# Writing out a loop of 22 chunks on three of five engines, in a transformer tower with routed experts

## The chip, the cores and the metric

The kernel runs on one core of a Trainium2 chip. A core has five engines with instruction streams of their own: TensorE (PE), VectorE (DVE), ScalarE (ACT), GpSimd (POOL) and SyncE (SP), which only starts DMA transfers here. They wait for each other through semaphores. The metric is the device time of one execution in microseconds (us); less is better.

## The reference, cut to what matters

128 rows of 128 tokens become positions, positions pick rows of a table, and one transformer block runs over them. The part that matters here is the second half: a layer norm, a router that keeps 6 of 8 experts, the 8 experts and a shared one, and the residual.

```python
h = tok(x, weights)                                  # positions -> rows of the table
h = h + attn(layernorm(h), ...)
h = h + ffn(layernorm(h), router_w, w_gate, w_up, w_down, ws_gate, ws_up, ws_down)

scores = softmax(x @ router_w)
topk_w, topk_idx = top_k(scores, 6)
g, u = einsum('td,edf->etf', x, w_gate), einsum('td,edf->etf', x, w_up)
f_all = einsum('etf,efd->ted', silu(g) * u, w_down)
y = sum(take_along_axis(f_all, topk_idx) * topk_w)   # over the 6 experts
y = y + (silu(x @ ws_gate) * (x @ ws_up)) @ ws_down
```

## The kernel before

The program has two stages. The first, some 145 us, builds the positions, does the attention and leaves its result in one wide tile, `ctxT`. In column b of the tokens only some b + 2 positions can occur, so 8448 distinct rows are computed for 16384 tokens, and the output rows are gathered from them.

The second, the expert stage, walks these rows in 22 chunks of 384 rows (`NC`, `C`). A chunk does ten blocks `j`, one per expert and two for the shared one, two at a time in five steps `p`. For each block TensorE multiplies the normalised rows by the gate and up weights (`gate`, `up`, each product split in three matmuls, lines 512 to 514, high and low halves of both operands), ScalarE applies silu (line 780), VectorE multiplies silu by up (`hidden`, line 1032), ScalarE rounds the product to its high half (`hid_high`, line 785), GpSimd computes the low half (`hid_low`, line 1179), and TensorE multiplies both by the down weights (`down`). VectorE adds each down product, weighted by the router, to the chunk's rows (`add_experts`, lines 1044 and 1046, and line 1048 for the shared expert). The shared block of chunk c is added at the start of chunk c + 1. `down` for one piece waits until VectorE has added the piece two before it, since the two share a bank of PSUM.

Between these the engines prepare the next chunk: TensorE's `project`, `transpose_x` and `route`, VectorE's `residual`, `variance`, `normalise` and `x_low`, GpSimd's `fetch_rows`, `ctx_low` and `inverse_std`. At a chunk's start TensorE transposes the router's logits (`route_back`, line 564, three small matmuls) and VectorE does the softmax and the ranking, from the copy of line 991 on (`softmax_in`, `softmax_out`). GpSimd also starts the gathers of finished rows (line 1171) in the same queue as `hid_low`; SyncE stores chunks and writes output.

What each engine does in which order is written out by hand: every engine has a function `chunk(c, par)` whose instructions stand in the program's order, and waits on semaphores whose values follow from the chunk's number c. Nothing is scheduled by a planner. The function `all_chunks` calls `chunk` for chunk 0, then for two chunks a turn in a loop of ten turns over a register (line 349), then for chunk 21. In the loop c is a register, so the wait values and some addresses are computed by register instructions on the engine itself (in the order below they carry line 315, the helper that waits). All five engines use `all_chunks`.

Of the kernel before, what the change touches and what calls it, by code (L numbers as in the profile page):

```python
# [54 lines left out]
NC = ROWS // C  # L55
# [65 lines left out]
def tower(nc, x, table, consts, rows_of, w_qk, w_v, b_qk, b_v, b_o, w_ffn, out):  # L121
    ctx = ExitStack()
    with ctx:
# [222 lines left out]
        def all_chunks(eng, chunk):  # L346

            chunk(0, 0, first=True)
            with eng.Fori(0, STEPS) as i:
                chunk(2 * i + 1, 1)  # L350
                chunk(2 * i + 2, 0)
            chunk(NC - 1, 1, last=True)


        @block.sync
        def _(sp):
# [35 lines left out]
            def chunk(c, par, first=False, last=False):  # L392
                if not first:
                    store(c - 1, 1 - par)
                    write_out(c - 1, 1 - par, (c - 1) * WB, REST - (c - 1) * WB if last else WB)
            all_chunks(sp, chunk)
            store(NC - 1, 1)
            write_out(NC - 1, 1, REST, NB - REST)
# [8 lines left out]
        def _(pe):  # L407
# [231 lines left out]
            def chunk(c, par, first=False, last=False):  # L639
                nxt, npar = c + 1, 1 - par  # L640
                after(pe, xlo_done, 3 * (c + 1))
                for p in range(5):
# [29 lines left out]
                    if len(ahead) > 1 and not last:  # L672
                        ahead[1]()
                    back(2)
            all_chunks(pe, chunk)
            for t in range(CT):
                down(NC - 1, 1, 4, t)
# [3 lines left out]
        def _(act):  # L681
# [10 lines left out]
            for i in range(8):  # L692
                act.wait_ge(score_max, i + 1)
                for j in range(2):
                    h = 4 * (2 * (i // 4) + j) + i % 4
                    last = A(Es[:, h, :], bank[i][:, j * NPOS:(j + 1) * NPOS], ACT.Exp, bias=nmax[:, h:h + 1], scale=SCALE)
# [70 lines left out]
            def logits_out(c, par):  # L767
                after(act, router_ps, c + 1)
                A(logits_t, front_bank(c, par, 6)[0:2 * E, 0:C], ACT.Copy).then_inc(logits_sb, 1)
# [24 lines left out]
            def chunk(c, par, first=False, last=False):  # L794
# [14 lines left out]
                        x_high(c + 1, 1 - par, 1)  # L809
                if not last:  # L810
                    logits_out(c + 1, 1 - par)
            all_chunks(act, chunk)


        @block.vector
        def _(dve):
# [5 lines left out]
            for t in range(2):  # L822
                last = V.bn_stats(stats[:, t, :], t2[:, t, :])
            link(last)
            for t in range(2):
                last = V.bn_aggr(mv[:, t, :], stats[:, t, :])
# [99 lines left out]
            def normalise(c, par):  # L926
                after(dve, rstd_done, c + 1)
                after(dve, xT_ps, 3 * c)
                for t in range(CT):
                    V.tensor_scalar((xn_first if first_chunk(c) else xn)[:, t, :], acc[:, par, t, :], mv[:, t, 0:1], rstd[:, t:t + 1],  # L930
                                    ALU.subtract, ALU.mult).then_inc(xn_done, 1)
# [19 lines left out]
            for g in range(NG):  # L951
                dve.wait_ge(rden_ready, g + 1)
                for q in range(QUADS):
                    u = QUADS * g + q
                    dve.wait_ge(unit_ps, u + 1)
                    if q == 0 and g >= 2:
                        for k in range(K):
                            dve.wait_ge(tr_ps[k], sum(gg <= g - 2 for gg, _, _ in BATCHES))
                    V.tensor_tensor(
                        ctxn[:, g % 2, :, q * 4 * HD:(q + 1) * 4 * HD].rearrange("p b (h d) -> p h b d", h=4),  # L960
                        bank[4 + u % 2].rearrange("p (h b d) -> p h b d", h=4, b=GB),
                        rden[:, g % 2, q * 4 * GB:(q + 1) * 4 * GB].rearrange("p (h b) -> p h b", h=4).unsqueeze(3)
                        .to_broadcast([P, 4, GB, HD]), ALU.mult).then_inc(unit_norm, 1)
                    if q == 1 and g < NG - 1:
                        sums_inverse(g + 1)
                    elif q >= 2 and 2 * g + q - 2 < LOW_STEPS - 1:
                        weights_low(2 * g + q - 2)
                    if g == NG - 1 and q == 0:
                        residual(0, 0, 0)
                        residual(0, 0, 1)  # L970
                    if g == NG - 1 and q == 1:
                        residual(0, 0, 2)
                        variance(0)
                    if g == NG - 1 and q == 2:
                        normalise(0, 0)
# [75 lines left out]
            def chunk(c, par, first=False, last=False):  # L1051
                nxt, npar = c + 1, 1 - par
                for p in range(5):
# [32 lines left out]
                    back(2)  # L1086
                    if p == 2 and not last:
                        normalise(nxt, npar)
            all_chunks(dve, chunk)
            for t in range(CT):  # L1090
                add_experts(NC - 1, 1, 4, t)

# [2 lines left out]
        def _(pool):  # L1095
# [11 lines left out]
            for i in HOT_POOL:  # L1107
                w = hot_width(i)
                for b in range(GB * i, GB * (i + 1)):
                    last = G.tensor_scalar(onehot[:, b, 0:w], iota[:, 0:w], pos[:, b:b + 1], None, ALU.is_equal)  # L1110
                last.then_inc(hot_pool, 1)

            def fetch_rows(c, par):

                def step(t):
                    if t == 0:
                        after(pool, h2_done, 3 * (c - 1))
                        G.tensor_copy(table_idx[:, par, :], rows_sb[:, bass.ds(CT * c, CT)].bitcast(U32)).then_inc(idx_done, 1)  # L1118
                        after_alone(pool, idx_done, c + 1)
                    G.indirect_dma_start(out=(emb_first if first_chunk(c) else emb[:, par])[:, t, :], out_offset=None, in_=biased_dram[:, :],  # L1120
                                         in_offset=bass.IndirectOffsetOnAxis(ap=table_idx[:, par, t:t + 1], axis=0)
                                         ).then_inc(emb_in[par], 16)
                return step

            def inverse_std(c):
                after(pool, veps_done, c + 1)
                G.tensor_tensor(rstd, veps, minus_half, ALU.pow).then_inc(rstd_done, 1)

            def ctx_low(c):
                after(pool, ctxhi_done, c + 1)  # L1130
                G.tensor_tensor(ctx_lo[:, :, :], ctxT[:, :, bass.ds(c * C, C)], ctx_hi[:, :, :].bitcast(F32), ALU.subtract).then_inc(ctxlo_done, 1)  # L1131
# [5 lines left out]
            for g in range(NG):  # L1137
                after(pool, unit_ps, QUADS * (g - 1))
                for i in range(5, GB):
                    last = G.tensor_scalar(cv[:, g % 2, i, :], v, count[:, GB * g + i:GB * g + i + 1], None, ALU.mult)  # L1140
# [21 lines left out]
            def gather(m, par, b0, n):  # L1162

                def step(i):
                    if i == 0:
                        after(pool, gath_free[par], nth(m, par, 16) + 16)
                        G.tensor_copy(out_idx[:, par, 0:n], pos_row[:, bass.ds(b0, n)]).then_inc(gidx_done, 1)  # L1167
                        for s in (stored_a, stored_b):
                            after_alone(pool, s[par], nth(m, par, 16) + 16)
                        after_alone(pool, gidx_done, m + 1)  # L1170
                    G.indirect_dma_start(out=gath[:, par, i, :], out_offset=None, in_=rows_dram[:, :],  # L1171
                                         in_offset=bass.IndirectOffsetOnAxis(ap=out_idx[:, par, i:i + 1], axis=0)
                                         ).then_inc(gathered[par], 16)
                return step

            def hid_low(c, par, j):
                after(pool, hhi_done, 10 * c + j + 1)
                slot = (10 * par + j) % 4
                G.tensor_tensor(hid_lo[:, slot, :], hid[:, j % 2, :], hid_hi[:, slot, :].bitcast(F32), ALU.subtract).then_inc(hlo_done, 1)  # L1179

            def chunk(c, par, first=False, last=False):
                rows = fetch_rows(c + 2, par)
                n = 0 if first else REST - (c - 1) * WB if last else WB
                result = gather(c - 1, 1 - par, (c - 1) * WB, n)
                if not last:
                    ctx_low(c + 1)
                for j in range(FB):
                    hid_low(c, par, j)
                    if not last:
                        if j < CT:  # L1190
                            rows(j)
                        if j == 4:
                            inverse_std(c + 1)
                    if 3 <= j < 3 + n:
                        result(j - 3)
            all_chunks(pool, chunk)
            for i in range(NB - REST):
                gather(NC - 1, 1, REST, NB - REST)(i)
            for par in range(2):
# [45 lines left out]
```

## Time and profile before

| what | value |
|---|---|
| time, median of three runs | 975.65 us (974.91 to 976.23) |
| span of the profiled execution, first to last instruction | 970.4 us |
| mean granted TensorE clock, share of full speed | 0.989 |
| TensorE busy | 917.4 us, 95% |
| VectorE busy | 694.3 us, 72% |
| GpSimd busy | 564.7 us, 58% |
| ScalarE busy | 338.7 us, 35% |

The profile shows one execution. It gives the span of that execution, from its first to its last instruction, and not its time as the runs are timed; the median of the runs is 5.2 us above that span, which is what lies around it. The span is the profiled execution's own time as far as it is known. Busy time excludes what an engine's sequencer does alone: register instructions, branches and waits.

In the rows below, a line of the timeline has the start in us, the length in us, the engine, the line of the code, the operation, the tile written and the tiles read, shapes, and in brackets the idle time ahead with what ended it. "issue" as the releaser means that the engine waited for nothing that the profile shows.

### The profile page before, as it was taken

How to read it: one execution, taken by the hardware profiler on the slowest of the kernel's cores; microseconds unless marked ns; L12 is line 12 of the kernel's file. 1: busy time of each engine (PE TensorE's matmuls, PEld its weight loads, DVE VectorE, ACT ScalarE, POOL GpSimd, SP SyncE). 2: the span in 40 equal slices, each digit the busy share in tenths (PEclk: the TensorE clock that was granted, in tenths of full speed). 3: DMA queues.
4: the chain of work that ended last, by engine and by line, in shares of the span. 5: the costliest groups of instructions: out<-in, count | busy, mean ns of one | idle time of the engine just before them, and what ended most of it. 6: DMA issues, size and time to landing. Idle time of an engine off the chain costs nothing.

```text
span 970.4 us, 20548 instructions
## 1 busy us (share of the span) xinstructions
PE 917.4 (95%) x6380; PEld 882.5 (91%) x6380; DVE 694.3 (72%) x1671; ACT 338.7 (35%) x742; POOL 564.7 (58%) x602
## 2 busy tenths in 40 slices
PE   5999999999999999999999999999999999999992
PEld 4899979999899899899899999899999999989992
DVE  7576638778678678688688688687687687687762
ACT  3746633332333332333333333323323333323330
POOL 6696515466566566566566566566565565665552
PEclk9799999999999999999999999999999999999997
DMA  9800000121212212212212212212112212212212
GB/s 319 312 1 18 1 18 17 31 65 54 77 46 73 77 38 78 69 46 79 71 44 76 71 48 77 70 45 80 62 54 76 66 53 78 66 49 79 68 39 82
DMA packets 32045, 67.26 MB, mean 69 GB/s; under 512 B 4674, under 2 KB 22468, under 8 KB 31716
## 3 DMA queue, kind: packets, MB, share of 16 engines
q1 hardware_dynamic: 22516, 40.69, 11.3%
q0 software_dynamic: 9456, 25.83, 10.1%
q14 instruction: 56, 0.46, 0.2%
q8 instruction: 17, 0.28, 0.1%
HBM read 32.29 MB, written 34.21 MB: 69 GB/s over the span
## 4 chain that ended last, share of the span: by engine, by line
PE 82%; issue 8%; POOL 4%; DVE 2%; ACT 1%; DMA 1%; POOLq 0%; ACTq 0%; SPq 0%; DVEq 0%
PE psum L512 23%; PE psum L513 22%; PE psum L514 22%; PE psum L612 6%; PE psum L499 3%; POOL ctx_lo L1131 2%; PE psum L544 1%; POOL hid_lo L1179 1%; DMA region<-in_w_qk 1%; ACT ctx_hi L733 1%; PE psum L486 1%; DVE region L1032 1%; PE psum L467 1%; PE psum L424 1%; PE psum L614 1%
## 5 line engine op out<-in xcount | busy, mean ns | idle before, releaser
L1179 POOL TENSOR_TENSOR hid_lo<-region,hid_hi 128x384 fp32r<-128x384 f32 x220 | 224.9, 1022 | 267.3 <-ACT hid_hi L785 266.6
L512 PE MATMUL psum<-xT_hi,wgu_hi 128*128 128x384 f32 x880 | 298.0, 339 | 0.0
L513 PE MATMUL psum<-xT_lo,wgu_hi 128*128 128x384 f32 x880 | 295.4, 336 | 0.0
L514 PE MATMUL psum<-xT_hi,wgu_lo 128*128 128x384 f32 x880 | 295.2, 335 | 0.0
L785 ACT ACTIVATE hid_hi<-region 128x384 fp32r<-128x384 f32 x220 | 115.6, 525 | 440.5 <-DVE region L1032 440.5
L512 PE MATMUL psum<-wdn_hi,hid_hi 128*128 128x256 f32 x660 | 192.9, 292 | 21.8 <-DVE region L1048 10.8
L514 PE MATMUL psum<-wdn_hi,hid_lo 128*128 128x256 f32 x660 | 185.7, 281 | 0.0
L513 PE MATMUL psum<-wdn_lo,hid_hi 128*128 128x256 f32 x660 | 185.6, 281 | 0.0
L512 PEld LDWEIGHTS psum<-xT_hi,wgu_hi 128*128 128x128 f32 x880 | 165.6, 188 | 0.9 <-ACT ctxT L751 0.3
L513 PEld LDWEIGHTS psum<-xT_lo,wgu_hi 128*128 128x128 f32 x880 | 165.7, 188 | 0.0
L514 PEld LDWEIGHTS psum<-xT_hi,wgu_lo 128*128 128x128 f32 x880 | 165.2, 188 | 0.0
L1032 DVE TENSOR_TENSOR region<-psum,region 128x384 f32<-128x384 f32 x220 | 121.8, 554 | 54.1 <-PE psum L514 45.5
L512 PEld LDWEIGHTS psum<-wdn_hi,hid_hi 128*128 128x128 f32 x660 | 124.2, 188 | 32.0 <-issue 13.4
L1171 POOL DMA_INDIRECT region<-compact_rows,out_idx x128 | 125.4, 980 | 42.8 <-POOL out_idx L1167 17.3
L780 ACT ACTIVATE region<-psum 128x384 f32<-128x384 f32 x220 | 107.7, 489 | 102.0 <-PE psum L514 102.0
L1044 DVE SCALAR_TENSOR_TENSOR region<-psum,small,region 128x256 f32<-128x256 f32 x264 | 125.5, 476 | 21.8 <-PE psum L514 18.2
L1046 DVE SCALAR_TENSOR_TENSOR region<-psum,small,region 128x256 f32<-128x256 f32 x264 | 127.8, 484 | 9.4
L513 PEld LDWEIGHTS psum<-wdn_lo,hid_hi 128*128 128x128 f32 x660 | 124.7, 189 | 0.0
L514 PEld LDWEIGHTS psum<-wdn_hi,hid_lo 128*128 128x128 f32 x660 | 124.5, 189 | 0.0
L1120 POOL DMA_INDIRECT region<-biased_rows,table_idx x66 | 65.1, 987 | 24.8 <-POOL table_idx L1118 17.8
L612 PE MATMUL psum<-region 128*128 128x128 f32 x512 | 69.9, 279 | 1.0 <-DVE small L950 0.8
L936 DVE TENSOR_TENSOR xT_lo<-psum,xT_hi 128x256 fp32r<-128x256 f32 x66 | 27.8, 424 | 57.7 <-ACT xT_hi L764 57.6
(162 smaller groups left out, 1085.0 us busy)
## 6 DMA issues: line engine op xcount, KB each, us to landing
out<-region SPq DMA_DIRECT2D x20, 768.0 KB, 3.5
compact_rows<-keep SPq DMA_DIRECT2D x1, 8448.0 KB, 30.2
compact_rows<-region SPq DMA_DIRECT2D x22, 256.0 KB, 2.2
ctxT<-in_w_ffn SPq DMA_DIRECT2D x1, 4104.0 KB, 16.5
compact_rows<-region SPq DMA_DIRECT2D x22, 128.0 KB, 1.7
region<-compact_rows,out_idx POOLq DMA_INDIRECT x128, 3.3
region<-biased_rows,table_idx POOLq DMA_INDIRECT x66, 2.7
region<-in_w_qk SPq DMA_DIRECT2D x1, 1024.0 KB, 7.8
```

The costliest lines, as they stand in the source:

```text
L512: mm(o, lhs[0], rhs[0], start=start, stop=False)
L513: mm(o, lhs[0], rhs[1], start=False, stop=False)
L514: return mm(o, lhs[1], rhs[0], start=False, stop=stop)
L612: last = mm(o, ET[:, h, :], cv[:, g % 2, :, h * HD:(h + 1) * HD], start=True, stop=whole)
L780: A(sg[:, j % 2, :], bank[2 * (j % 2)][:, 0:C], ACT.Silu).then_inc(silu_done, 1)
L785: A(hid_hi[:, (10 * par + j) % 4, :], hid[:, j % 2, :], ACT.Copy).then_inc(hhi_done, 1)
L1032: V.tensor_tensor(hid[:, j % 2, :], bank[2 * (j % 2) + 1][:, 0:C], sg[:, j % 2, :], ALU.mult).then_inc(hid_done, 1)
L1044: V.scalar_tensor_tensor(a, b[:, 0:D], w[:, 2 * p:2 * p + 1], a, ALU.mult, ALU.add).then_inc(acc_half, 1)
L1046: V.scalar_tensor_tensor(a, b[:, D:2 * D], w[:, 2 * p + 1:2 * p + 2], a, ALU.mult, ALU.add).then_inc(acc_done, 1)
L1120: G.indirect_dma_start(out=(emb_first if first_chunk(c) else emb[:, par])[:, t, :], out_offset=None, in_=biased_dram[:, :], in_offset=bass ...
L1171: G.indirect_dma_start(out=gath[:, par, i, :], out_offset=None, in_=rows_dram[:, :], in_offset=bass.IndirectOffsetOnAxis(ap=out_idx[:, par ...
L1179: G.tensor_tensor(hid_lo[:, slot, :], hid[:, j % 2, :], hid_hi[:, slot, :].bitcast(F32), ALU.subtract).then_inc(hlo_done, 1)
```

## The change

A second function, `every_chunk`, calls `chunk` 22 times with plain numbers, and ScalarE, VectorE and GpSimd use it in place of `all_chunks`. TensorE and SyncE go on with `all_chunks`, its loop and its registers. The work, its order on each engine, the semaphores and the values waited for are the same.

```diff
+        def every_chunk(chunk):
+
+            for c in range(NC):
+                chunk(c, c % 2, first=(c == 0), last=(c == NC - 1))
...
@@ ScalarE
-            all_chunks(act, chunk)
+            every_chunk(chunk)
...
@@ VectorE
-            all_chunks(dve, chunk)
+            every_chunk(chunk)
...
@@ GpSimd
-            all_chunks(pool, chunk)
+            every_chunk(chunk)
```

The new function is five lines long, so every line of code behind it moves down by five: line 991 becomes 996, 1032 becomes 1037, 1131 becomes 1136 and so on.

VectorE before, at the loop's end: the last product and additions of the second chunk of a turn, and the branch to the loop's head; what follows stands behind the loop and belongs to chunk 21.

```order
L1032 TENSOR_TENSOR region<-psum,region 128x384
L315 REGISTER_ALU
L1044 SCALAR_TENSOR_TENSOR region<-psum,small,region 128x256
L315 REGISTER_ALU
L1046 SCALAR_TENSOR_TENSOR region<-psum,small,region 128x256
L349 REGISTER_ALU
L349 COMPARE_AND_BRANCH
L991 COPY region<-psum 128x24
```

And at the loop's head, from the jump into it: the first instructions of the first chunk of a turn.

```order
L349 UNCONDITIONAL_BRANCH
L349 ISA
L991 COPY region<-psum 128x24
L315 ISA
L993 TENSOR_TENSOR region<-psum,region 128x24
L995 TENSOR_REDUCE small<-region 128x3
L315 REGISTER_ALU
L997 TENSOR_TENSOR region<-region,small 128x24
L315 ISA
L315 REGISTER_ALU
L1032 TENSOR_TENSOR region<-psum,region 128x384
```

VectorE with the change, the same place between chunks 2 and 3.

```order
L1037 TENSOR_TENSOR region<-psum,region 128x384
L1049 SCALAR_TENSOR_TENSOR region<-psum,small,region 128x256
L1051 SCALAR_TENSOR_TENSOR region<-psum,small,region 128x256
L996 COPY region<-psum 128x24
L998 TENSOR_TENSOR region<-psum,region 128x24
L1000 TENSOR_REDUCE small<-region 128x3
L1002 TENSOR_TENSOR region<-region,small 128x24
L1037 TENSOR_TENSOR region<-psum,region 128x384
```

The branch and all register instructions are gone (before, the loop holds 114 rows of them on VectorE, 47 on ScalarE and 38 on GpSimd, the jump into it among them); the other instructions follow each other in the same order, and 22 written chunks stand where four stood (chunk 0, two in the loop, chunk 21).

## Rows read from the trace of the kernel before

**Rows 1.** The page, busy time of each engine, share of the span and instructions

```profile
PE 917.4 (95%) x6380; PEld 882.5 (91%) x6380; DVE 694.3 (72%) x1671; ACT 338.7 (35%) x742; POOL 564.7 (58%) x602
```

**Rows 2.** Timeline of TensorE: line 564 in chunks 1 to 5 and 21

```profile
179.94 0.35 PE L564 MATMUL psum<-keep,special 16*128 16x16 f32 x3
...
215.65 0.35 PE L564 MATMUL psum<-keep,special 16*128 16x16 f32 x3
...
251.43 0.35 PE L564 MATMUL psum<-keep,special 16*128 16x16 f32 x3
...
289.85 0.35 PE L564 MATMUL psum<-keep,special 16*128 16x16 f32 x3
...
325.56 0.35 PE L564 MATMUL psum<-keep,special 16*128 16x16 f32 x3
...
918.98 0.35 PE L564 MATMUL psum<-keep,special 16*128 16x16 f32 x3
```

**Rows 3.** TensorE's waits, 175 to 920 us: us in total, times, longest

```profile
PE psum L512 <- DVE region L1048: 10.5, 9, 1.3
PE psum L512 <- POOL hid_lo L1179: 9.1, 9, 1.0
```

**Rows 4.** Timeline of TensorE behind the first branch back: its two waits

```profile
257.68 0.38 PE L512 MATMUL psum<-wdn_hi,hid_hi 128*128 128x256 f32 x1 [1.14 <-DVE region L1048]
...
262.47 0.38 PE L512 MATMUL psum<-wdn_hi,hid_hi 128*128 128x256 f32 x1 [0.99 <-POOL hid_lo L1179]
```

**Rows 5.** Line 349's sequencer records, 248 to 256 us: ns min/median/max, first/last start

```profile
L349 PEldq COMPARE_BRANCH  x1: 242/242/242, 248.4 to 248.4; - x1
L349 PEldq FUSED_REGOPS  x1: 59/59/59, 248.7 to 248.7; - x1
...
L349 ACTq COMPARE_BRANCH  x1: 45/45/45, 249.9 to 249.9; - x1
L349 ACTq FUSED_REGOPS  x1: 65/65/65, 250.2 to 250.2; - x1
...
L349 POOLq COMPARE_BRANCH  x1: 58/58/58, 250.4 to 250.4; - x1
L349 POOLq FUSED_REGOPS  x1: 50/50/50, 250.6 to 250.6; - x1
...
L349 DVEq COMPARE_BRANCH  x1: 63/63/63, 251.1 to 251.1; - x1
...
L349 SPq COMPARE_BRANCH  x1: 50/50/50, 251.9 to 251.9; - x1
...
L349 DVEq FUSED_REGOPS  x1: 63/63/63, 254.1 to 254.1; - x1
```

**Rows 6.** Timeline of VectorE behind the first branch back (chunk 3)

```profile
254.19 0.18 DVE L991 COPY region<-psum 128x24 f32<-128x24 f32 x1 [2.71 <-issue]
...
256.74 0.56 DVE L1032 TENSOR_TENSOR region<-psum,region 128x384 f32<-128x384 f32 x1 [1.72 <-PE psum L514]
257.21 0.75 DVE L1048 TENSOR_TENSOR region<-psum,region 128x256 f32<-128x256 f32 x2
```

**Rows 7.** Timeline of VectorE in the chunk before it, entered in sequence

```profile
216.04 0.18 DVE L991 COPY region<-psum 128x24 f32<-128x24 f32 x1 [0.34 <-PE psum L564]
...
218.01 0.41 DVE L1048 TENSOR_TENSOR region<-psum,region 128x256 f32<-128x256 f32 x1
```

**Rows 8.** VectorE's waits at line 991 over the whole span

```profile
DVE region L991 <- issue: 23.9, 9, 2.8
...
DVE region L991 <- PE psum L564: 8.4, 13, 4.3
```

**Rows 9.** Timeline of GpSimd: the second low half, chunks 2 and 3

```profile
222.04 1.16 POOL L1179 TENSOR_TENSOR hid_lo<-region,hid_hi 128x384 fp32r<-128x384 f32 x1 [0.28 <-ACT hid_hi L785]
...
261.23 1.00 POOL L1179 TENSOR_TENSOR hid_lo<-region,hid_hi 128x384 fp32r<-128x384 f32 x1
```

**Rows 10.** Timeline of TensorE: where chunk 2 first uses that low half

```profile
224.09 0.28 PE L512 MATMUL psum<-wdn_hi,hid_hi 128*128 128x256 f32 x1
```

## The prediction

> **What bounds the kernel now.** I read the busy shares first: TensorE is busy for 95% of the span [rows 1], so a change on other engines is worth what TensorE waits for them, and no more. So the second thing to find is TensorE's pace. Each chunk of the expert stage runs one group of three small transposes (line 564), and the starts of these groups are a clock of the stage [rows 2]. The reader is to see two spacings. From 179.94 to 215.65 and on to 251.43 us they are 35.71 and 35.78 us. From 251.43 to 289.85 it is 38.42, then 35.71 again to 325.56. The long chunk is the odd one, the first of a turn of the loop; but the first turn, which is entered without a branch back, has no long chunk: 71.49 us from 179.94 to 251.43. From 251.43 to 918.98 there are nine more turns, together 667.55 us, 74.17 each. Nine times 71.49 is 643.4, so the nine turns are 24.1 us longer than nine copies of the first.
>
> The third view is TensorE's waits inside the stage [rows 3]. Only two kinds are left, nine times each: for VectorE's addition (line 1048), 10.5 us, and for GpSimd's low half of the hidden tile (line 1179), 9.1 us. Nine is the number of branches back that lead to another turn (ten turns). The 19.6 us of idle are less than the 24.1 of lengthening, since the profile counts idle from a matmul's modelled end, behind which the next would have started earlier, and the first matmul behind each wait is slow (0.38 us, against 0.28 usual) [rows 4, 10]. I take the spacing, which needs no model.
>
> Why do the waits come at a branch back? The loop line's own records show when each engine branches and when it executes the first thing at the loop's head [rows 5]: TensorE 248.4 to 248.7, ScalarE 249.9 to 250.2, GpSimd 250.4 to 250.6, VectorE 251.1 to 254.1. Three engines need 0.2 to 0.3 us, VectorE 3.0. Its first copy then starts at 254.19, with 2.71 us of idle that no other engine ends, and a second hole of 1.72 us stands before the product at 256.74 [rows 6]; that one is put down to TensorE, but line 1032's inputs were ready long before, and it repeats the first: VectorE executes a dozen instructions and again has none. In the chunk without a branch the same copy has 0.34 us of idle, and it was waiting for TensorE [rows 7]. Over the whole run the copy of line 991 waited nine times without a releaser, 23.9 us, and thirteen times for TensorE's transposes [rows 8]. Nine and thirteen make the 22 chunks: a chunk reached by a branch back pays, a chunk reached in sequence doesn't. I read this as VectorE's code not being at hand after the branch.
>
> **The change part by part.** *VectorE without branches.* Measured from the chunk's clock group, VectorE's first addition starts 2.36 us on in the quiet chunk (215.65 to 218.01) and 5.78 on behind a branch (251.43 to 257.21): 3.42 late [rows 2, 6, 7]. That makes TensorE's first wait, 1.14 us at 257.68 [rows 4]. The same lateness runs on through ScalarE to GpSimd: its second low half ends 7.55 us on in the quiet chunk (223.20) and 10.80 on behind a branch (262.23), 3.25 late [rows 2, 9]. TensorE uses it at 224.09 in the quiet chunk, 0.89 behind its end [rows 10]; so 3.25 less 0.89 is 2.36, and with the 0.24 from that end to the matmul at 262.47 [rows 4] TensorE is 2.60 late. The spacing says 2.71 (38.42 less 35.71). Without the branch both waits go, as they are one lateness seen twice. Sum: 9 x 71.49 against 667.55, a gain of 24.1 us; by the second route 9 x 2.60 = 23.4.
>
> What is late next? In the quiet chunk TensorE has no idle above its pipeline's own, by [rows 3] (all waits are accounted for by nine turns), so the floor is TensorE's 35.7 us per chunk, and nothing beyond 24.1 can be gained in this stage by the other engines.
>
> *Register arithmetic.* Wait values and addresses that were computed from the loop's counter become constants: over a hundred register instructions of VectorE, some forty of ScalarE and some thirty of GpSimd vanish from each turn. They stand in quiet chunks too, where TensorE never waits, so I cost them at nothing; TensorE's matmuls cover them. They could hand back only slack.
>
> *ScalarE and GpSimd.* Their branch costs 0.3 and 0.2 us [rows 5] and lies before work that waits anyway. Gain: none. Loss: today they run the same loop code ten times; written out, each chunk's code is new. The price of code that isn't there is bounded by VectorE's holes: from nothing (the first turn, which ran code never run before) to 2.71 of TensorE's time per chunk. I take nothing, since chunks 1 and 2 are exactly that case, on all three engines.
>
> *VectorE's written-out code* has the same unknown, with the same bounds, and the same value taken for the same reason: at 215.65 and 251.43 the clock had not slipped. For the range I keep a third of the chunks, 8, each with one hole of 1.6 us of which 0.89 is slack: 8 x 0.7 = 5.7 us.
>
> *TensorE and SyncE* keep their loops. TensorE's branch takes 0.3 us of its sequencer [rows 5] and has no wait of TensorE beside it [rows 3]: what is queued ahead covers it, and stays. If that cover were gone it would cost 0.3 x 9 = 2.7 us, inside the range.
>
> The span is 970.4 us; the median of three runs is 975.65 (974.91 to 976.23), 5.2 more than the span, which I carry over. 975.65 - 24.1 = 951.5 us, 2.5% less; the span would be 946.3.
>
> **The rivals.** *Code supply (slower).* Every chunk is code met for the first time, and if the stream isn't fetched ahead, each of chunks 1 to 21 starts with VectorE's 3.42 us of lateness, and TensorE pays 2.71: 21 x 2.71 = 56.9 in place of 24.1, or 1008.4 us. It decides from 24.1 / 21 = 1.15 us a chunk. For it: VectorE's holes show that code comes from a distance at a price of microseconds, and three engines would now stream where two had their loops at hand. Against it: the first turn and the copy's thirteen waits for TensorE, all in sequence, none without a releaser [rows 2, 8]. The Trainium skill says the same in "Runtime: NRT & Kernel Launch" (Instruction fetch mechanics): straight code is fetched ahead while the page before it runs, the crossing of a 16 KiB page is mostly hidden, and a taken branch outside the two pages held must wait for a fetch. By that rule this rival costs next to nothing, and the trace agrees in chunks 1 and 2, at 35.71 and 35.78 us.
>
> *Half of it stays.* TensorE's second wait has an end of its own on GpSimd: the low half stands in line behind a gather that GpSimd issues. If that queue, and not VectorE, set it, 9.1 us [rows 3] would remain: 960.6. Against it: the quiet chunk has the same gather and the low half is 0.89 early.
>
> *No effect.* VectorE would be late at each second chunk for a cause that stays, such as what SyncE or TensorE do at their own loop's end. Then 975.65. For it: these two loops still turn there. Against it: SyncE's records at 251.9 lie behind VectorE's branch, and VectorE's hole is ended by no engine.
>
> **How the numbers follow.** The forecast, all holes gone and none new, 0.85. Half stays, 0.05. No effect, 0.03. Code supply, slower, 0.05. A mixture between 957 and 970, 0.02. The range: low 949.5 is the forecast less the spread of the runs (0.7) and less 18 chunks of 0.07 us, by which the two quiet spacings differ (1.3); high 957 is the forecast plus the 5.7 of scattered holes. About 0.82 lies in it. Runs can tell 0.2%, some 2 us: faster by more than that 0.92, within it 0.03, slower 0.05.
>
> **What would show it.** Right: the transposes' spacing is 35.7 in every chunk from the second on; TensorE's waits for the addition and the low half are gone from the stage; the copy has no wait without a releaser; the loop line is left with TensorE's and SyncE's records. Wrong: holes without a releaser on VectorE, ScalarE or GpSimd spread over all chunks (code supply), or a wait for the low half with VectorE on time (half stays), or odd chunks of 38.4 (no effect). Code supply at more than 1.15 us a chunk would turn the sign.

## The result and the profile after

| | before | after |
|---|---|---|
| median of the runs, us | 975.28 (973.93 to 976.23) | 948.79 (947.31 to 950.34) |
| ratio, 95% interval | | 0.9736 [0.972, 0.9753] |
| span of the profiled execution, us | 970.4 | 948.3 |
| first transposes of the expert stage (chunk 0), us | 145.09 | 149.26 |
| chunk 1 to chunk 21, us | 739.04 | 714.24 |
| chunk 21 to the end of the span, us | 51.44 | 49.92 |

The kernel is 26.5 us faster by the medians; forecast were 24.1, and 948.79 lies 0.7 us under the low end of the range. The two profiled spans are only 22.1 us apart, since the first stage, which the change doesn't touch, took 4.2 us longer in the execution of after that was profiled. The row that can be compared is the expert stage: 739.04 less 714.24 is 24.8 us.

TensorE's timeline after, as in [rows 2] (line 564 is now 569), chunks 1 to 4 and 21:

```profile
184.12 0.35 PE L569 MATMUL psum<-keep,special 16*128 16x16 f32 x3
...
219.80 0.35 PE L569 MATMUL psum<-keep,special 16*128 16x16 f32 x3
...
255.54 0.35 PE L569 MATMUL psum<-keep,special 16*128 16x16 f32 x3
...
291.22 0.35 PE L569 MATMUL psum<-keep,special 16*128 16x16 f32 x3
...
898.36 0.35 PE L569 MATMUL psum<-keep,special 16*128 16x16 f32 x3
```

The spacings are 35.68, 35.74 and 35.68 us, and 714.24 over 20 chunks is 35.71 on the mean: no chunk is long. TensorE's waits between 140 and 900 us, as in [rows 3]:

```profile
PE psum L517 <- POOL hid_lo L1184: 1.2, 1, 1.2
PE psum L504 <- ACT ctxT L756: 0.3, 1, 0.3
```

Both lie ahead of chunk 1, at the start of the stage; the nine and nine are gone. VectorE's timeline at the start of chunk 3, where [rows 6] had 2.71 us of idle and the first addition 5.78 us behind the transposes, and its waits at the copy over the span, as in [rows 8]:

```profile
255.93 0.18 DVE L996 COPY region<-psum 128x24 f32<-128x24 f32 x1 [0.34 <-PE psum L569]
...
257.88 0.42 DVE L1053 TENSOR_TENSOR region<-psum,region 128x256 f32<-128x256 f32 x1
```

```profile
DVE region L996 <- PE psum L569: 11.5, 22, 4.3
```

The addition starts 2.34 us behind the transposes (255.54), as it did in a quiet chunk, and all 22 copies wait for TensorE. The busy row, [rows 1]:

```profile
PE 916.1 (97%) x6380; PEld 885.5 (93%) x6380; DVE 691.6 (73%) x1671; ACT 340.0 (36%) x742; POOL 564.2 (59%) x602
```

The work is the same to the instruction; TensorE's share rose because the span shrank.

The 26.5 us aren't filled by 24.8. The table's last row has the rest: from chunk 21 to the end it takes 1.5 us less, for which the forecast had no term. The DMA view of the moments behind VectorE's last addition (packets, MB and share by queue; then issues with size and us to landing), first before (954.3 to 958 us):

```profile
q1 hardware_dynamic: 416, 0.39, 32.6%
q8 instruction: 1, 0.02, 1.6%
...
compact_rows<-region SPq DMA_DIRECT2D x1, 128.0 KB, 3.3
```

then after (933.5 to 938 us):

```profile
q1 hardware_dynamic: 416, 0.39, 26.1%
...
compact_rows<-region SPq DMA_DIRECT2D x1, 128.0 KB, 1.8
```

The last store is the same, 416 packets, but before, one packet of instructions (16 KB by the queue's totals, 0.28 MB in 17) runs among them, and the store lands after 3.3 in place of 1.8 us. GpSimd's last gathers wait for that landing. 24.8 + 1.5 = 26.3 of the 26.5.

### The profile page after: what moved, and what is told of

Same layout as the page of the kernel before. It is cut to its first block, busy times and chain, and to the rows that moved or that the text cites. A ratio compares the mean times of both kernels' runs of the same rounds, so it can differ in the third digit from the quotient of the medians.

```text
span 948.3 us, 18755 instructions
## 1 busy us (share of the span) xinstructions
PE 916.1 (97%) x6380; PEld 885.5 (93%) x6380; DVE 691.6 (73%) x1671; ACT 340.0 (36%) x742; POOL 564.2 (59%) x602
## 3 DMA queue, kind: packets, MB, share of 16 engines
q0 software_dynamic: 9456, 25.83, 10.5%
## 4 chain that ended last, share of the span: by engine, by line
PE 95%; DVE 2%; DMA 1%; POOL 1%; issue 1%; ACT 0%; POOLq 0%; SPq 0%; DVEq 0%
PE psum L517 27%; PE psum L518 26%; PE psum L519 26%; PE psum L617 6%; PE psum L504 3%; PE psum L549 2%; DMA region<-in_w_qk 1%; PE psum L559 1%; PE psum L561 1%; PE psum L472 1%; PE psum L491 1%; PE psum L569 1%; PE psum L429 1%; PE psum L619 1%; PE psum L478 0%
## 5 line engine op out<-in xcount | busy, mean ns | idle before, releaser
L1184 POOL TENSOR_TENSOR hid_lo<-region,hid_hi 128x384 fp32r<-128x384 f32 x220 | 226.9, 1032 | 244.9 <-ACT hid_hi L790 244.4
L964 DVE TENSOR_TENSOR region<-psum,region 128x512 f32<-128x512 f32 x64 | 43.9, 686 | 34.2 <-PE psum L617 26.1
```

## Experiments

**VectorE alone.** ScalarE and GpSimd get their loops back.

```diff
 # against the changed kernel
-            every_chunk(chunk)        # ScalarE, GpSimd
+            all_chunks(act, chunk)    # and all_chunks(pool, chunk)
```

> Only VectorE is written out; ScalarE and GpSimd go back to the loop of two chunks a turn. Theory (VectorE alone lacks its code behind the branch back): the whole gain stays, 26.5 us, so 949 us, ratio 0.973, and every chunk from the second on at 35.7 us. Rival (the branches of ScalarE and GpSimd hold TensorE too, since their low halves come late): the share of GpSimd's wait stays, some 1.0 us at nine branches, so about 958 us, with odd chunks at 36.7.

Measured: 948.62 us, ratio 0.9723 [0.9709, 0.9736]; chunk 1 to chunk 21 takes 714.29 us. The whole gain is VectorE's.

**ScalarE and GpSimd alone.** The changed kernel with VectorE back in its loop.

```diff
-            every_chunk(chunk)        # VectorE
+            all_chunks(dve, chunk)
```

> ScalarE and GpSimd are written out, VectorE keeps the loop. Theory: no change within 0.2%, 975 us, nine odd chunks of 38.4, and line 991's copy waits nine times without a releaser. Rival (half of the lateness is GpSimd's own): 9 us faster, 966, odd chunks of 37.4.

Measured: 974.84 us, ratio 1.0 [0.999, 1.001]. VectorE's waits at the copy in this kernel are those of [rows 8]:

```profile
DVE region L996 <- issue: 25.0, 9, 4.1
...
DVE region L996 <- PE psum L569: 8.4, 13, 4.3
```

So the low half that TensorE waited for came late because of VectorE: with GpSimd's loop back and VectorE written out (the run above) TensorE has no wait left in the stage. The rival of a GpSimd queue with an end of its own is out.

**One branch back.** VectorE loops over ten chunks a turn.

```diff
+        def long_turns(eng, chunk, n):
+            chunk(0, 0, first=True)
+            with eng.Fori(0, (NC - 2) // n) as i:
+                for k in range(n):
+                    chunk(n * i + k + 1, (k + 1) % 2)
+            chunk(NC - 1, 1, last=True)
...
-            every_chunk(chunk)             # VectorE
+            long_turns(dve, chunk, 10)
```

> VectorE loops over ten chunks a turn, two turns, so one branch back in place of nine; its register arithmetic stays; ScalarE and GpSimd are written out. Theory (the price is of the branch back, not of the registers): one long chunk, the eleventh, at 38.4 us, all others at 35.7, so the full gain less 2.7: about 951.5 us. Rival (the register arithmetic slows VectorE in every chunk, and constants are what brought the gain): most of the gain is gone, 965 us or more.

Measured: 952.41 us, ratio 0.9771 [0.9756, 0.9786]. Chunk 11 takes 38.22 us (536.82 to 575.04 by the transposes), the other spacings from chunk 1 on lie between 35.69 and 35.76. The new loop's records on VectorE show the one hole, 536.5 to 539.3:

```profile
L362 DVEq COMPARE_BRANCH  x1: 74/74/74, 536.5 to 536.5; - x1
L362 DVEq FUSED_REGOPS  x1: 62/62/62, 539.3 to 539.3; - x1
```

All the register arithmetic is still there and costs nothing; the branch back is what costs.

**The kernel before, a second profile.** No edit.

> The kernel before, unchanged, for a second profile of it: 975.3 us, ratio 1.000. It tells how much the first stage and the end differ from one execution to the next (predicted gain 24.1, measured 26.5): if these vary by 2 us or more between profiles of one kernel, while the nine long chunks stay at 38.4 (spacing between the second and the last chunk within 0.5 us of 739.0), the extra 2.4 us are no effect of the stage; if the long chunks are 38.7 here, the profile of before was a mild one of them.

Measured: 975.04 us, ratio 0.9992 [0.9983, 1.0002]. The stage from chunk 1 to chunk 21 takes 739.35 us, against 739.04; chunk 0's transposes start at 149.35 us, against 145.09; the end takes 51.47, against 51.44. So the first stage differs by 4 us between executions of one kernel, the nine long chunks and the end don't.

**ScalarE with a long loop.** The changed kernel with `long_turns(act, chunk, 10)` on ScalarE.

```diff
-            every_chunk(chunk)             # ScalarE
+            long_turns(act, chunk, 10)
```

> ScalarE loops over ten chunks a turn (two turns, one branch back); VectorE and GpSimd are written out. ScalarE's loop of two chunks cost 0.3 us a branch. Theory (what counts is whether the code at the loop's head is still at hand, so the length of the loop decides, not the engine): this long loop's one branch back shows a hole of 2.5 to 3.5 us between ScalarE's branch and the first record at the head, and chunk 11 is up to 3 us longer; time 949 to 952 us. Rival (only VectorE behaves so): 0.3 us again, no long chunk, 948.7.

Measured: 948.56 us, ratio 0.9721 [0.9702, 0.974]. The loop's records on ScalarE at its one branch back:

```profile
L362 ACTq COMPARE_BRANCH  x1: 50/50/50, 537.6 to 537.6; - x1
L362 ACTq FUSED_REGOPS  x1: 59/59/59, 540.0 to 540.0; - x1
```

2.4 us, where its loop of two chunks, 132 instructions long, needed 0.3 [rows 5]; this one is five times as long. It isn't VectorE's peculiarity: a loop too long to stay at hand pays on ScalarE as well. TensorE lost 0.3 us by it (chunk 11 takes 36.00), less than the "up to 3" allowed for; that slack of silu at a chunk's start covers the rest is argued, not measured.

**Small loops on VectorE.** 21 loops of two turns, each a branch back to code at hand.

```diff
             def chunk(c, par, first=False, last=False):    # VectorE
                 nxt, npar = c + 1, 1 - par
+                if not first:
+                    with dve.Fori(0, 2):
+                        dve.wait_ge(zeroed, 2)
```

> The changed kernel, and at the head of each of chunks 1 to 21 VectorE runs a loop of two turns over one wait that is already fulfilled: 21 branches back, to code that is surely at hand. Theory: each costs 0.1 to 0.3 us on VectorE, inside its slack of about 2.1 us there; time as the changed kernel, 948.7, all chunks 35.7. Rival (a branch back on VectorE costs 3 us wherever it goes): 21 chunks some 2.2 us longer, 995 us.

Measured: 948.23 us, ratio 0.9734 [0.9716, 0.9752]; chunk 1 to 21 takes 714.21 us. A branch back on VectorE is free where its target is at hand.

**The kernel before, VectorE's code moved.** 48 fulfilled waits ahead of chunk 0; the loop is untouched. In the build the 48 waits became 24 instructions, so the shift is half of what was expected.

```diff
 # against the kernel before
+            for _ in range(48):
+                dve.wait_ge(zeroed, 2)
             all_chunks(dve, chunk)
```

> The kernel before, with 48 fulfilled waits put into VectorE's stream ahead of chunk 0, where VectorE idles for 4 us; its loop is the same, only 48 instructions further on in memory. Theory (code comes in blocks, and the second hole, 1.7 us, is the end of the block in which the loop's head lies, a dozen instructions on): the second hole is gone, the first stays, VectorE is 1.7 in place of 3.4 us late, the wait for the addition goes and the wait for the low half is about 0.9; odd chunks 36.4 to 36.7, time 957 to 960 us. Rival (the second hole is a wait for an input): 975.4 us, both holes as before.

Measured: 948.12 us, ratio 0.9722 [0.9707, 0.9737]. Neither forecast came: both holes are gone, and chunk 1 to chunk 21 takes 714.40 us, with all five engines in their loops. The loop's records at the first branch back, 252.0 to 252.3:

```profile
L349 DVEq COMPARE_BRANCH  x1: 63/63/63, 252.0 to 252.0; - x1
L349 DVEq FUSED_REGOPS  x1: 63/63/63, 252.3 to 252.3; - x1
```

And the DMA queues from 260 to 890 us, here:

```profile
q0 software_dynamic: 7632, 20.85, 12.5%
q1 hardware_dynamic: 9664, 20.19, 8.4%
```

and in the kernel before:

```profile
...
q14 instruction: 41, 0.34, 0.2%
```

Before, 41 packets of instructions (0.34 MB, so 8 KB each) go to the core in the stage, five in every turn; with the code moved by 24 instructions there is none, so the loop stays at hand. So my theory of the holes was too small. VectorE's loop has 330 instructions. If code comes in blocks of 128 and four are held, of which one is fetched ahead, a loop that touches three blocks stays and one that touches four drives its own head out in every turn. Whether 330 instructions touch three or four depends on where the head lies. The second hole, a dozen instructions behind the head, says that before it lay near place 118 of its block. The next two runs test this.

**Moved by 80 and by 128.** The same with 80 and 128 instructions, each a fulfilled wait with an increment (`after_alone`), so that none are paired; some stand ahead of the loop, the others in the first stage.

```diff
 # against the kernel before; 40 + 40, or 34 + 44 + 50 at three places
+            for _ in range(40):
+                after_alone(dve, zeroed, 2)
```

> The kernel before with 80 instructions that do nothing (a fulfilled wait and an increment each) ahead of VectorE's loop, which stays as it is, 330 instructions long. New theory, from the run with a shift of 24: VectorE holds four blocks of 128 instructions and fetches one ahead, so a loop stays at hand if it touches three blocks and is fetched anew at each branch back if it touches four. The second hole a dozen instructions behind the head puts the head near place 118 of its block in the kernel before; with 80 more it is near place 70, and 70 + 330 = 400 is more than 3 x 128 = 384: four blocks, so nine holes of about 2.9 us at the branch back return, without the second one; odd chunks 35.9 to 36.8, code packets in each turn. Rival (any shift brings the loop to rest, or the extra waits change the phase): no holes, all chunks 35.7, no code packets in the stage. Time of the first for 36.4: about 957 plus what the extra instructions cost in the first stage (up to 5 us).

> The same with 128 such instructions, one whole block. New theory: the loop lies in its blocks exactly as in the kernel before: both holes (2.9 and 1.6 us) at nine branches, odd chunks 38.3 to 38.5, time 975 plus what the extra instructions cost in the first stage (up to 7 us). Rival (the shift helps by moving the loop away from something else, and more of it does no harm): all chunks 35.7, 949 to 955.

Measured by 80: 965.41 us, ratio 0.9899 [0.9884, 0.9914]. By 128: 975.68 us, ratio 1.001 [1.0001, 1.0019]. The loop's records at the first branch back, by 80:

```profile
L349 DVEq COMPARE_BRANCH  x1: 62/62/62, 255.3 to 255.3; - x1
L349 DVEq FUSED_REGOPS  x1: 63/63/63, 258.2 to 258.2; - x1
```

TensorE's waits in the stage, by 80 and then by 128:

```profile
PE psum L512 <- POOL hid_lo L1183: 7.6, 9, 1.0
PE psum L512 <- DVE region L1050: 0.5, 1, 0.5
```

```profile
PE psum L512 <- DVE region L1052: 10.5, 9, 1.9
PE psum L512 <- POOL hid_lo L1185: 9.0, 9, 1.0
```

Moved by one block, the kernel is the one before again, hole for hole: [rows 3] has 10.5 and 9.1. Moved by 80, the first hole is back (2.9 us) and the second isn't: the wait for the addition is all but gone, the wait for the low half stays. Both have 42 packets of 8 KB in the stage (260 to 890 us), five a turn again. Odd chunks behind a branch take 36.8 to 37.1 us in all but one (37.9), a little over the forecast 36.8, and the time lies above the 957 to 962 us that were forecast.

Part of that is no hole: moved by 80, chunks 1 and 2, ahead of any branch, already take 36.0, and so does every even chunk behind them. VectorE's records show why. Counted from the loop's head as record 0, it pauses for 0.4 us ahead of record 137, and ahead of record 9 in the first turn, in the kernel before and moved by 128; moved by 80 it does so ahead of records 57 and 185, in all ten turns. Without such a pause the same records follow each other after 0.04 to 0.09 us. The two places are 128 apart and move with the shift, so they are borders of the blocks, crossed without a branch. In chunk 2 (its transposes start at 215.65 us before and at 219.60 moved by 80) the later one stands ahead of the product, first before and then moved by 80:

```profile
220.84 0.56 DVE L1032 TENSOR_TENSOR region<-psum,region 128x384 f32<-128x384 f32 x1 [0.67 <-PE psum L514]
```

```profile
225.15 0.56 DVE L1034 TENSOR_TENSOR region<-psum,region 128x384 f32<-128x384 f32 x1 [1.02 <-PE psum L514]
```

That is 5.19 and 5.55 us into the chunk. The lateness of 0.36 runs on to the addition behind it, and the first two matmuls of TensorE's next `down` come 0.2 and 0.3 us late.

**TensorE's loop.** First all five engines written out, then TensorE alone.

```diff
 # against the changed kernel
-            all_chunks(pe, chunk)     # and all_chunks(sp, chunk)
+            every_chunk(chunk)
```

> TensorE and SyncE are written out as well, no loop is left. Theory (TensorE's branch of 0.3 us is covered and TensorE is the floor): no change against the changed kernel, 948.7 within 1 us. Rival 1 (TensorE's branch and register work cost it some tenths a turn): 2 to 3 us faster, 946. Rival 2 (TensorE's long stream of code can't be fetched ahead): slower, over 955, with holes in the matmuls.

Measured: 945.23 us, ratio 0.9698 [0.9685, 0.9711]: the fastest version here, ahead of the changed kernel by 3.6 us. Rival 1 holds: every chunk takes 35.55 us, 0.16 less than 35.71, and chunk 1 to chunk 21 takes 710.98, 3.3 less than 714.24. Most of it lies in one place. TensorE's timeline behind the second pair of x transposes in chunk 5, the changed kernel and then this one:

```profile
349.46 0.39 PE L549 MATMUL psum<-keep,region 128*128 128x128 f32 x2
349.73 0.38 PE L517 MATMUL psum<-wdn_hi,hid_hi 128*128 128x256 f32 x1
```

```profile
346.36 0.38 PE L549 MATMUL psum<-keep,region 128*128 128x128 f32 x2
346.50 0.36 PE L517 MATMUL psum<-wdn_hi,hid_hi 128*128 128x256 f32 x1
```

From the transposes to the next matmul it is 0.27 in the loop and 0.14 without. These matmuls are short, so there may be little queued to cover the register instructions and waits between them; that these are the cause is argued, as only the loop as a whole was taken away.

```diff
 # against the kernel before
-            all_chunks(pe, chunk)
+            every_chunk(chunk)
```

> The kernel before with TensorE alone written out; VectorE, ScalarE, GpSimd and SyncE keep their loops, VectorE's unshifted. Theory (the run with all five written out gained 0.16 us a chunk, 35.55 against 35.71, by TensorE's own register instructions, apart from VectorE's holes): quiet chunks 35.55, odd ones 38.2 to 38.4 since TensorE waits at VectorE's addition there, 972 us, 3 us faster than before. Rival (the 0.16 came from SyncE's loop or from the loops together): 975.

Measured: 969.26 us, ratio 0.9949 [0.9935, 0.9962]. Quiet chunks take 35.55 us, so the 0.16 is TensorE's own and not SyncE's; chunks behind VectorE's branch take about 38.0 (37.94 to 38.56). The gain is 5.4 and not 3 us: the stage from chunk 1 to chunk 21 takes 733.97 in place of 739.04, as the chunks behind the branch gained more than 0.16 too, and the end took 49.9 us, without the code packet among the store's. The two come to 6.6 us, from one profile of each kernel; the medians show 5.4. Queue 8, from which that packet came, over the whole span, in the kernel before and then in this one:

```profile
q8 instruction: 17, 0.28, 0.1%
```

```profile
q8 instruction: 52, 0.85, 0.4%
```

It has 52 packets in the two kernels that write TensorE out, and 16 or 17 in all others: it carries TensorE's code.

## Why the prediction was right, and where not

**VectorE pays for the branch back.** Right for this kernel: alone it gives the whole gain, the two others alone give none. Nine long chunks became short, and the two waits of TensorE were one lateness.

**The size in the stage.** 24.1 forecast, 24.8 measured. The mis-sized term is the pace of a turn without a branch: 71.49 us was taken from one turn, and two chunks of the changed kernel take 71.42 on the mean; nine times 0.07 is 0.6 of the missing 0.7, and the first turn, shorter by the same, is the rest.

**The end of the program.** No term stood for it, and it gave 1.5 us. This is the step that put the measured time under the range: it was taken for granted that behind the stage nothing changes. The packet is TensorE's code (queue 8). Before, it starts at 955.7 us, within the last store; in the changed kernel it comes at 949.3, behind the end of the span. It falls into the store in the profiles of the kernel before, of its second profile, of ScalarE and GpSimd alone, of ten chunks a turn and of the shifts by 80 and 128 (store landed after 3.3 to 3.6 us, end of 51.4 to 51.7), and in none of the other seven (1.8 us, 49.9 to 50.2). These six are the kernels in which TensorE loops and VectorE has a hole at a branch; why TensorE's code is then fetched earlier stays open.

**Register arithmetic at nothing.** Right for VectorE: moved by 24 instructions, the kernel before has all of it and the stage takes 714.40 us, against 714.24 written out. TensorE kept its loop, and without it a chunk takes 0.16 us less, by its register arithmetic as argued above; the prediction had weighed TensorE's branch there (0.3 a turn, covered), and not the arithmetic.

**ScalarE and GpSimd, no gain and no loss; code supply.** Right: no long chunk and no copy without a releaser in 22 chunks of code that runs once. The Trainium skill's rule of the page "Runtime: NRT & Kernel Launch" (Instruction fetch mechanics), that straight code is fetched ahead, agrees with every chunk of the changed kernel, none of which is long. Its second half, that a branch waits where the target isn't held, agrees too; its blocks of 16 KiB, two of them, don't fit VectorE here, whose packets have 8 KB and whose holes come back after a shift of 128 instructions. The measurement decides.

**What the code not at hand meant.** The prediction read it as a price of the branch. It was a price of the place and the length: the loop was 330 instructions long and began near the end of a block. The change removed the loop; 24 idle instructions would have done the same in the stage.

**The 5.2 us around the span.** Not what it was taken for: the runs of after have 2.0 us around theirs (950.34 less 948.3). The rest was a profiled execution with a quick first stage. It cancelled, because the gain was taken off the median.

## What to carry to other kernels

Look at a loop's own records, the branch and the first thing at its head, on every engine: some 0.3 us means that the code stays at hand, 3 us that it is fetched anew in each turn. If it is, the remedy may be a few instructions ahead of the loop that move its head, or a shorter body; writing the loop out needs no such placing, and straight code cost no time here, on all five engines together (35.55 us a chunk). It isn't free wherever it lies: in the kernel moved by 80, block borders crossed in sequence cost TensorE 0.3 us a chunk. Then ask what else ends the turn: TensorE, once it is the only bound, pays for its own loop, here with 0.16 us a chunk, most of it behind short matmuls.

## What the runs showed of the hardware that was not expected

A shift of VectorE's code by 24 instructions was worth 27 us (975.08 to 948.12), by 80 it was worth 9 and by 128 nothing. VectorE's code came in packets of 8 KB, five a turn, where its loop didn't stay, and not one where it did. Even without a branch VectorE paused for 0.4 us at places 128 instructions apart, and these places moved with the shift. ScalarE showed a hole of 2.4 us once its loop was ten chunks long. TensorE's code comes in packets of 16 KB in a queue of its own, and one of them among the packets of a store goes with a landing 1.5 us later, in six of 13 profiles. That four blocks are held, one of them fetched ahead, fits the five packets a turn and all these runs, but was inferred from them.
